# Gathers of three attention layers issued in pairs, each pair behind a wait for TensorE's transposes

## The edit

GpSimd no longer issues a batch at once. It issues two gathers at a time, and ahead of each pair waits until TensorE has done the transposes of a certain node group (`pe_nt`) or slot group (`pe_at`). Which one is worked out from the plan when the kernel is built: pair number k of a layer, counted over all batches, stands behind the k-th node or slot group of that layer's plan, at most the last one that is two items ahead of the batch's first piece. The number of gathers and their order are as before.

```diff
+STEP = 2
...
+            first_tick = [min(t for t, (n, a, w) in enumerate(plan) if w is not None and w[0] == layer) - 2 for layer in range(L)]
+            piece_tick = {}
+            for t, (n, a, w) in enumerate(plan):
+                if w is not None and w[1] is not None:
+                    piece_tick.setdefault((w[0], w[1]), t)
+
+            def after_items(layer, b, count):
+                seen, t, what, value = 0, first_tick[layer], "nodes", 0
+                while seen < count and t < piece_tick[layer, b] - 2:
+                    n, a, w = plan[t]
+                    if n is not None and n < NODES:
+                        seen, what, value = seen + 1, "nodes", n + 1
+                    if a is not None and a[1] <= AG:
+                        seen = seen + 1
+                        if n is None and a[1] > 0:
+                            what, value = "edges", a[0] * AG + a[1]
+                    t += 1
+                return what, value
...
                     for b, (r0, r1) in enumerate(BATCHES):
-                        self.resident_gather(self.row_i, self.th[layer], XW, got[b], range(2 * r0, 2 * r1))
+                        for c in range(2 * r0, min(2 * r1, USED), STEP):
+                            what, value = after_items(layer, b, c // STEP)
+                            if what == "nodes":
+                                wait(pool, pe_nt, value)
+                            else:
+                                wait(pool, pe_at, value)
+                            self.resident_gather(self.row_i, self.th[layer], XW, got[b], range(c, min(c + STEP, 2 * r1)))
```

## The computation

```python
def layer(h_in, p):
    Wl, asl, adl, Wel, ael, bl, gl, bel = p
    h = h_in @ Wl
    a = (h @ asl)[src_f] + (h @ adl)[dst_f] + ea_f @ (Wel @ ael)
    a = jnp.where(a > 0, a, 0.2 * a)
    m = jax.ops.segment_max(a, dst_f, num_segments=n)
    ea = jnp.exp(a - m[dst_f])
    denom = jax.ops.segment_sum(ea, dst_f, num_segments=n)
    alpha = ea / denom[dst_f]
    out = jax.ops.segment_sum(h[src_f] * alpha[:, None], dst_f, num_segments=n) + bl
    mu = jnp.mean(out, axis=-1, keepdims=True)
    var = jnp.var(out, axis=-1, keepdims=True)
    out = (out - mu) * jax.lax.rsqrt(var + 1e-05) * gl + bel
    return (out, None)
h, _ = jax.lax.scan(layer, x, (W, att_src, att_dst, W_e, att_edge, bias, ln_gamma, ln_beta))
```

## Where the time went without the edit

| | |
|---|---|
| time, median of 3 runs | 4961.03 us (4953.85 to 4983.9) |
| the profiled execution | 4922.33 us, span 4920.6 us |
| PE busy | 3040.0 us (62%) |
| DVE busy | 2637.4 us (54%) |
| ACT busy | 2245.0 us (46%) |
| POOL busy | 1923.9 us (39%) |
| mean granted TensorE clock | 0.74 |
| gathers of the layers (L684), first to last start | 2637.1 to 4306.9 us |

### One profiled run, no edit

The page is one execution under the profiler, slowest core; times in us unless marked ns, Lnnn a source line. Parts: engine busy times, 40 slices in busy tenths (PEclk is TensorE's granted clock), DMA queues, the critical chain, the costliest instruction groups (busy, mean ns, idle before and its releaser), DMA issues. The chain is left out here.

```text
span 4920.6 us, 67479 instructions
## 1 busy us (share of the span) xinstructions
PE 3040.0 (62%) x18099; PEld 2447.4 (50%) x18099; DVE 2637.4 (54%) x8154; ACT 2245.0 (46%) x5893; POOL 1923.9 (39%) x1994
## 2 busy tenths in 40 slices
PE   1183008997887787785664039991089991058675
PEld 1062006775443454443563039990079881057665
DVE  2083008998444565796562017770047881068876
ACT  0072008886111344675453027770057770057765
POOL 6605760000553563663664730007700007700465
PEclk8596559998776787997776569895588875586655
DMA  3293016665554343454663237772256763255443
GB/s 116 69 333 115 12 38 210 222 223 178 149 154 124 88 117 112 127 172 146 177 202 121 63 102 244 219 225 63 59 183 205 226 197 84 66 171 196 142 133 96
DMA packets 419338, 723.50 MB, mean 147 GB/s; under 512 B 76431, under 2 KB 137908, under 8 KB 418606
## 3 DMA queue, kind: packets, MB, share of 16 engines
q1 hardware_dynamic: 350990, 610.53, 38.1%
q0 software_dynamic: 63040, 107.35, 8.7%
q10 hardware_dynamic: 5024, 2.30, 0.2%
HBM read 428.65 MB, written 321.10 MB: 152 GB/s over the span
## 5 line engine op out<-in xcount | busy, mean ns | idle before, releaser
L684 POOL DMA_INDIRECT msgs<-t_gat,row_i x591 | 566.9, 959 | 1149.7 <-DMA t_gat<-t_hn 923.1
L1739 PE MATMUL t_p_q<-mean_col,t_nsq 128*128 128x1 f32 x2352 | 341.5, 266 | 288.7 <-issue 248.0
L1739 PEld LDWEIGHTS t_p_q<-mean_col,t_nsq 128*128 128x128 f32 x2352 | 350.7, 228 | 301.1 <-issue 301.1
L2246 ACT ACTIVATE t_nnt<-t_p_nt,cxt 128x512 f32<-128x512 f32 x294 | 200.6, 682 | 592.8 <-remote 356.8
L700 POOL DMA_INDIRECT dg_g_ring<-t_xw,src_i x197 | 189.4, 961 | 648.2 <-DVE slot_id L1203 572.6
L2083 PE MATMUL t_p_nt<-ident,t_nh 128*128 128x128 f32 x1176 | 219.5, 318 | 264.7 <-issue 179.2
L1732 PE MATMUL t_p_nh<-wx,t_nnt 128*128 128x132 f32 x1568 | 258.0, 314 | 185.8 <-issue 127.3
L2006 POOL DMA_INDIRECT out_rows<-t_hn,own_i x197 | 201.2, 1021 | 401.9 <-issue 335.3
L1732 PEld LDWEIGHTS t_p_nh<-wx,t_nnt 128*128 128x128 f32 x1568 | 222.1, 216 | 186.7 <-issue 186.1
L2083 PEld LDWEIGHTS t_p_nt<-ident,t_nh 128*128 128x128 f32 x1176 | 160.0, 164 | 280.6 <-issue 261.9
L828 PE MATMUL de_p_o<-wc,de_hh 128*128 128x128 f32 x1568 | 219.3, 284 | 112.1 <-DVE de_r L955 86.6
(11 more groups left out here) (411 smaller groups left out, 8704.4 us busy)
## 6 DMA issues: line engine op xcount, KB each, us to landing
t_gat<-t_hn SPq DMA_DIRECT2D x296, 264.0 KB
t_nh<-t_gat SPq DMA_DIRECT2D x294, 264.0 KB
t_x<-de_x SPq DMA_DIRECT2D x196, 256.0 KB
t_ah<-t_gat SPq DMA_DIRECT2D x150, 264.0 KB
t_gat<-de_h SPq DMA_DIRECT2D x98, 264.0 KB
t_xw<-in_x_map SPq DMA_DIRECT2D x28, 903.0 KB
de_xt<-in_x_t SPq DMA_DIRECT2D x98, 256.0 KB
t_xn<-t_x SPq DMA_DIRECT2D x98, 256.0 KB
```

What stands on the lines that cost most here:

```text
L684: self.nc.gpsimd.indirect_dma_start(out=self.msgs[:, c, 0:width], out_offset=None, in_=table, in_offset=bass.IndirectOffsetOnAxis(ap=idx[: ...
L1739: last = self.nc.tensor.matmul(p_q[:, j:j + 1], sq[:, j * D:(j + 1) * D], self.mean_col[:], start=True, stop=True)
L2246: nc.scalar.activation(nnt[:, g % 2], p_nt[:], ACT.Identity, bias=bias).then_inc(act_nt, 1)
```

## Timing with the edit

Change in run time: -9.5%.

The changed kernel takes 4504.98 us (median of 4 runs, 4480.55 to 4515.29), the kernel before 4972.47 us (4 runs): a ratio of 0.9054, 95% interval 0.9000 to 0.9108. The profiled execution has a span of 4496.0 us beside 4920.6; that execution of the kernel before was faster than each of its four runs, so the profiles show a little less gain than the medians.

The account below looks back on a forecast made before the run. Hand-offs held up by GpSimd's gather stream, not an engine, were taken to bound each layer's start. Savings of 157 us each in layers 0 and 1 and about 100 in layer 2, about 410 off 4961, gave 4555 us, range 4400 to 4740.

Parts of the forecast that it names:

- Hand-offs between engines are held up: Start of each attention layer: while GpSimd's 197 gathers run back to back, 249 us a layer, hand-offs between engines are held.
- The stall taken away: Layers 0 and 1: 249 us lose their stall, less four or five items done inside it (22 us): 227 us.
- An item that now runs beside a pair: Layers 0 and 1: some 70 gated items each cost about 1 us more beside the gathers, leaving 157 saved per layer.
- Layer 2: Last layer: 249 us less 110 of stream as before and 40 for slower items, so about 100 us saved.
- the 44 pairs without a rising wait: Layer 2: waits stop rising before each batch is out, leaving 5, 12 and 27 pairs ungated, 110 us of stream.
- The way to a slower kernel: All layers: each pair holds hand-offs 6.1 us, a gated item costs 8.6 us more, about 5,790 us; slower by over 1% 0.06.

## Afterwards

### Why the prediction was right

The main cause is shown. A long run of gathers without a pause makes the other engines see TensorE's results late, and nearly all work of a layer stands still until the run is over; the change puts a pause behind every pair. In the same part of layer 1, with the same 197 gathers, TensorE was busy 21 of 230 us before and 309 of 349 us after, and the layer took 580 us instead of 749. That it is the pause was shown by taking its other properties away. With the waits on TensorE replaced by waits that are always met, so that GpSimd never stopped, the kernel took 4936.67 us beside 4931.5 for the kernel before. With a wait for the landing of every eight gathers, and no tie to TensorE, it took 4533.95 beside 4915.21. With the tie kept, but 32 gathers behind each wait, the kernel took 4860.23 in one run, also beside 4915.21, and TensorE was busy 28 to 31% beside each block and 86 to 88% between them.

Point by point:

- Forecast 4555 us, 410 saved; measured 4505, 467 saved by the medians (4972 to 4505). The direction held, and so did the cause, that the unbroken stream holds up the layers and a pause frees them. That the total came so close is in part luck, as the terms below were off in both directions.
- "Hand-offs between engines are held up" was too wide. In the trace before, ScalarE's result reached VectorE in 0.03 us and TensorE in 0.15 us amid the stream; among these hand-offs only those from TensorE came late, 21 to 22 us after its latest start.
- The stall taken away was put at 227 us in each of the first two layers: 249 us of stream, less what was done inside it. In layer 1 it was larger: with the gathers of layers 1 and 2 left out, layer 1 took 486.0 us, 263 less than the 748.8 of the kernel before (those two executions began their layers 13 us apart, ahead of anything that was changed, so the 263 is good to some such amount).
- An item that now runs beside a pair was to cost 1 us more, 70 us a layer. The changed kernel's layer 1 took 580.1 us, 94 more than without gathers, or 1.24 us for each of the 76 node groups that ran beside them. This term was too small, and it left out the clock: 63 of the 94 us are longer matmuls, at a mean granted clock of 0.76 instead of 0.83. The two errors of layer 1 nearly cancel, 36 us against 24, so it gained 169 us where 157 was forecast; layer 0, which no run left without its gathers, gained 155.
- Layer 2 was put at 110 us for the 44 pairs without a rising wait and 40 us for slower items. Without gathers the layer was 107 us shorter, not 150; it gained 126 us where 100 was forecast. Not all of the ungated pairs held TensorE: the 27 in a row at the end did (13 us busy in 68), the 5 after the first batch's gated ones did not (12 us busy in 13).
- The way to a slower kernel, each pair leaving a hold of 6 us behind it, did not come about: with layer 1's gathers spread out in pairs TensorE was busy 88% of the time beside them, and at the place where the timeline was read ScalarE took up its transposes 0.04 us after their recorded end.

What stays open is how the gathers hold TensorE. It is not the bytes: 63 GB/s moved in the held stretch, 201 GB/s in the free one. It is not a queue of gathers that have yet to move: the last packets had moved 1.1 us after the last issue, while the hold outlasted that issue by 27 us. By the Trainium skill, "SBUF — State Buffer", Who interferes with whom, TensorE waits on no other engine for SBUF and DMA contends with none. By that rule the stream would be harmless to TensorE, but here TensorE was busy 21 of 230 us beside it; either the rule does not hold for such a stream or the hold does not come from SBUF ports, and no run here tells which. A run that bounds the gathers in flight without a pause was not tried, and the cause inside the chip was not found.

### What to carry to other kernels

Where all engines but GpSimd go quiet beside a long run of indirect DMAs, look at who waits for whom: if what wakes late is always what waits for TensorE, break the run. How often matters: a break of about 2.4 us after eight gathers gave 7.7%, one of 1.8 us after sixteen 0.4%; the length of the break was not varied by itself. And the pace must still meet the first use: pairs that waited for their own landing freed TensorE as well, but it then waited 489.5 us for late batches, and the kernel gained only 2.7%; a pause tied to the plan's own items gave 9.5%.

### What the runs showed of the hardware that was not expected

The hold builds up and outlasts its cause. In layer 1 stretches of eight gathers (10 us) with breaks of 2.2 us left TensorE busy 78% of the time, stretches of sixteen (20 us) with breaks of 1.8 us only 16%; after the unbroken stream it took 27 us without a gather until ScalarE saw TensorE's results promptly again. GpSimd's issue of a gather is not slowed in turn: 956 ns each in the held stretch and in the free one.
